# Expert tiles taken in pairs of 256 rows under one weight block, with seven single tiles at the end

### Which function is being tuned?

```python
# x, ctx: (16, 256, 256); wq, wk, wv: (256, 256); Wg: (8, 256); W1, W2: (8, 704, 256); W3: (8, 256, 704)
def xattn(q, c, wq, wk, wv):
    Q, K, V = c @ wq, q @ wk, q @ wv
    return softmax(Q @ K.T) @ V

def experts(x, Wg, W1, W2, W3):                 # x as 4096 rows
    scores = x @ Wg.T                           # 8 experts, the two best are taken
    top, idx = top_k(scores, 2)
    y = einsum('teh,edh->ted', silu(x @ W1[e].T) * (x @ W2[e].T), W3)   # for each expert e
    return sum over the two of top * y[t, idx]

x = x + tanh(g_xattn) * xattn(ctx, layernorm(x), wq, wk, wv)
x = x + tanh(g_ffn) * experts(layernorm(x), Wg, W1, W2, W3)
```

### What was edited?

Two tiles of the same expert become a pair: 32 pairs, then seven single tiles. In a pair each matmul of the gate and up blocks moves 256 rows past its stationary weight block, and each output is still made for 128 rows by 17 matmuls. In a single tile the rows are stationary and the weights move (64, 288 and 352 columns for the gate, twice 352 for the up part), and the hidden values are turned by six f32 transposes before they are split. The PSUM layout changes: gate and up of a pair take five and a half banks, both outputs share one, and the turned rows use the first bank of the gate. The eight first pairs are written out, 16 are in a loop of eight pairs with two turns, and the last eight pairs and the singles are written out. The rows of batches 10 to 15 are normalised and scattered among pairs 0 to 5, one batch for each pair, by the same engines as before; VectorE makes the longer tables for pairs and singles after pair 6. The rows of two tiles are loaded for each pair, and GpSimd still adds one tile at a time.

```diff
+    PAIRS = 32
+    SINGLES = MOE_TILES - 2 * PAIRS
+    SLOTS = PAIRS + SINGLES
+    EARLY = 8
+    LATE_PAIRS = PAIRS - EARLY
+    LATE = 2 * LATE_PAIRS + SINGLES
     AT_STEP = {2: 0, 3: 1, 5: 2, 6: 3, 8: 4, 9: 5, 11: 6, 12: 7, 14: 8, 15: 9}
-    AT_TILE = {1: 10, 3: 11, 6: 12, 8: 13, 11: 14, 13: 15}
+    AT_PAIR = {0: 10, 1: 11, 2: 12, 3: 13, 4: 14, 5: 15}
...
+        xg_t = carve(512, [2, KD, N2]).rearrange("p k c s -> p (k c s)").bitcast(F16).rearrange("p (k h c s) -> p k h c s", k=2, h=2, c=KD)
+        act_g = carve(1536, [KH * N2])
+        hid = carve(3072, [KH * N2])
+        hid_p = [carve(3072 + KH * N2, [2 * H]).bitcast(F16),
+                 w12_in[:].rearrange("p a c h -> p (a c h)")[:, 4 * D:4 * D + 2 * H].bitcast(F16)]
...
+        g_ps = flat_ps[:, 0:KF * N2]
+        gl_ps = flat_ps[0:HL, KF * N2:KH * N2]
+        ul_ps = flat_ps[HL:P, KF * N2:KH * N2]
+        u_ps = flat_ps[:, KH * N2:KM * N2]
+        g1_ps = psum[:, 0:2, 0:HB]
+        u1_ps = psum[:, 2:4, 0:HB]
+        ht_ps = flat_ps[:, 4 * BANK:4 * BANK + KH * P]
+        xt_ps = bank[0].bitcast(F16).rearrange("p (h c s) -> p h c s", h=2, c=KD)
+        y_ps = [bank[6][:, h * D:(h + 1) * D] for h in range(2)]
+        x10_ps = bank[1].rearrange("p (c s) -> p c s", c=KD)
...
+        def over_slots(eng, step, take=lambda i, n: None, planned=lambda: None):
+
+
+            def written(a, b):
+                for i in range(a, b):
+                    step(i, i // 2, i % 4, i % UNROLL, lambda m: 0 <= m < SLOTS)
+            written(-2, 0)
+            take(0, EARLY)
+            written(0, EARLY)
             planned()
-            with eng.Fori(0, turns) as r:
-                take(UNROLL * r + PEELED, UNROLL)
+            with eng.Fori(0, 2) as r:
+                take(UNROLL * r + EARLY, UNROLL)
                 for u in range(UNROLL):
-                    step(UNROLL * r + PEELED + u, UNROLL // 2 * r + (PEELED + u) // 2, (PEELED + u) % 4, u, lambda m: True)
-            take(last, MOE_TILES - last)
-            for i in range(last, MOE_TILES + 2):
-                peeled(i, i - last)
+                    step(UNROLL * r + EARLY + u, UNROLL // 2 * r + (EARLY + u) // 2, u % 4, u, lambda m: True)
+            take(PAIRS - UNROLL, UNROLL)
+            written(PAIRS - UNROLL, PAIRS)
+            take(PAIRS, SINGLES)
+            written(PAIRS, SLOTS + 1)
...
+                if isinstance(i, int) and i == EARLY - 2:
+                    pads()
+                    all_rows()
                 if on(i + 2):
 
                     wait_alone(sp, s_id, i + 1)
-                    at = sp.value_load(row_i[0:1, bass.ds(i + 2, 1)], min_val=0, max_val=E * REGION - P)
-                    sp.dma_start(xg[:, k, :], xs[bass.ds(at, P), :]).then_inc(s_row[k], 16)
-                if isinstance(i, int) and PEELED - E // 2 <= i < PEELED:
-                    for half in range(2):
-                        pad(2 * (i - (PEELED - E // 2)) + half)
-            over_moe_tiles(sp, moe_step, planned=all_rows)
+                    for h, (t, _, _) in enumerate(tiles(i + 2, (k4 + 2) % 4)):
+                        at = sp.value_load(row_i[0:1, bass.ds(t, 1)], min_val=0, max_val=E * REGION - P)
+                        sp.dma_start(xg[:, k, h, :], xs[bass.ds(at, P), :]).then_inc(s_row[k], 16)
+            over_slots(sp, moe_step)
...
+            def add_rows(i, k4):
+
+                for t, half, t8 in tiles(i, k4):
+                    if t8 % 2 == 0:
+                        if not (isinstance(t, int) and t == 0):
+                            pool.wait_ge(s_add[1], 16 * half)
+                    else:
+                        pool.wait_ge(s_add[0], 16 * half + 16)
+                    wait_alone(pool, s_y_copied, t + 1)
+                    pool.indirect_dma_start(
+                        out=out[:, :], out_offset=bass.IndirectOffsetOnAxis(ap=id_s[:, t8:t8 + 1], axis=0),
+                        in_=y_s[:, t8 % 4, :], in_offset=None, compute_op=ALU.add).then_inc(s_add[t8 % 2], 16)
+            for i in range(EARLY):
+                if i + 1 in AT_PAIR:
+                    second_deviations(AT_PAIR[i + 1])
+                    norm_rows(AT_PAIR[i + 1])
+                    low_rows(AT_PAIR[i + 1])
+                if i in AT_PAIR:
+                    scatter(AT_PAIR[i])
+                add_rows(i, i % 4)
...
+            def high(i, k):
+                if pair(i):
+                    act.wait_ge(s_hmul, i + 1)
+                    act.activation(hid_p[k][:, 0:KH * N2], hid, ACT.Copy).then_inc(s_hi, 1)
+                else:
+                    act.wait_ge(s_ht, i - PAIRS + 1)
+                    act.activation(hid_p[k][:, 0:KH * P], ht_ps, ACT.Copy).then_inc(s_hi, 1)
...
             def to_hidden(chunks, e, k):
 
                 for j in chunks:
-                    at = j * P if j < KH else 2 * BANK + (j - KH) * P
                     for q, w_part in enumerate((0, 1)):
                         for c in range(KD):
                             for x_part in range(2 - w_part):
-                                ins = pe.matmul(flat_ps[:, at:at + P], w12[w_part][:, c, bass.ds(e * (2 * H) + j * P, P)],
+                                ins = pe.matmul(flat_ps[:, j * N2:(j + 1) * N2], w12[w_part][:, c, bass.ds(e * (2 * H) + j * P, P)],
                                                 xg_t[:, k, x_part, c, :], start=(q == 0 and c == 0 and x_part == 0),
                                                 stop=(q == 1 and c == KD - 1))
                 return ins
...
+            def to_hidden_rows(dst, at, n, e, k):
+
+                for q, (x_part, w_part) in enumerate(PARTS):
+                    for c in range(KD):
+                        ins = pe.matmul(dst, xg_t[:, k, x_part, c, 0:P], w12[w_part][:, c, bass.ds(e * (2 * H) + at, n)],
+                                        start=(q == 0 and c == 0), stop=(q == len(PARTS) - 1 and c == KD - 1))
+                return ins
...
+            def turn_hidden(i):
+
+                pe.wait_ge(s_hmul, i + 1)
+                for c in range(KH):
+                    at = P + c * P if c < KF else 0
+                    ins = pe.transpose(ht_ps[:, c * P:(c + 1) * P], hid[:, at:at + P], ident[:])
+                ins.then_inc(s_ht, 1)
...
+            def to_output(i, k4, h, e):
+
+                n = N2 if pair(i) else P
+                t, _, t8 = tiles(i, k4)[h]
+                pe.wait_ge(s_lo, i + 1)
+                at_least(pe, s_y_copied, t)
+                parts = [(c, 0, c) for c in range(KH)] + [(c, 1, c) for c in range(KH)] + [(KH + c, 0, c) for c in range(KF)]
+                for q, (c, w_part, r) in enumerate(parts):
+                    ins = pe.matmul(y_ps[t8 % 2], hid_p[k4 % 2][:, c * n + h * P:c * n + (h + 1) * P],
+                                    w3[w_part][:, r, bass.ds(e * D, D)], start=(q == 0), stop=(q == len(parts) - 1))
+                ins.then_inc(s_y, 1)
...
                     if at == 0:
                         turn_probs(B - 1)
+                    at_least(pe, s_silu, i)
+                    at_least(pe, s_h5, i if pair(i) else PAIRS)
+                    pe.wait_ge(s_xgt, i + 1)
+                    if pair(i):
+                        if at == 0:
+                            to_hidden(range(4), expert[u], k)
+                            pe.wait_ge(s_v_copied, B)
+                            to_hidden(range(4, KH), expert[u], k).then_inc(s_g, 1)
+                            values(B - 1)
+                        else:
+                            to_hidden(range(KH), expert[u], k).then_inc(s_g, 1)
+                    else:
+                        to_hidden_rows(g1_ps[:, 0, 0:HL], HM, HL, expert[u], k)
+                        to_hidden_rows(g1_ps[:, 0, HL:HB], 0, HB - HL, expert[u], k)
+                        to_hidden_rows(g1_ps[:, 1, :], HB - HL, HB, expert[u], k).then_inc(s_g, 1)
+                    if at is not None and at - 1 in AT_PAIR:
+                        rank(AT_PAIR[at - 1])
+                        if AT_PAIR[at - 1] == B - 1:
+                            count(B)
+                if on(i - 2) and pair(i - 2):
+                    to_output(i - 2, (k4 - 2) % 4, 1, expert[u - 2])
+                if on(i):
                     at_least(pe, s_hmul, i)
                     if at == 0:
+                        to_hidden(range(KH, KM - 1), expert[u], k)
+                        pe.wait_ge(s_x2, B)
+                        to_hidden(range(KM - 1, KM), expert[u], k).then_inc(s_u, 1)
                         rank(IN_STEPS - 1)
+                    elif pair(i):
+                        to_hidden(range(KH, KM), expert[u], k).then_inc(s_u, 1)
+                    else:
+                        for b in range(2):
+                            ins = to_hidden_rows(u1_ps[:, b, :], H + b * HB, HB, expert[u], k)
+                        ins.then_inc(s_u, 1)
+                    if at in AT_PAIR:
+                        pe.wait_ge(s_silu, i + 1)
```

(166 more changed lines are left out.)

251 lines of the change are left out of this document (106 added, 145 removed).

### Where does the old version spend its time?

How to read it: one execution, slowest core, us unless ns; L and a number is a source line. 1 busy time by engine, 2 the same in 40 slices (tenths; PEclk the granted TensorE clock), 3 DMA queues, 4 the chain that set the end, 5 groups by cost and what they waited for, 6 DMA issues and landing times.

```text
span 791.0 us, 22422 instructions
## 1 busy us (share of the span) xinstructions
PE 706.6 (89%) x7087; PEld 589.9 (75%) x7088; DVE 348.8 (44%) x1025; ACT 346.9 (44%) x577; POOL 290.1 (37%) x277
## 2 busy tenths in 40 slices
PE   6888999887979988899997997999799799799994
PEld 5777888776868777787885885888688688588873
DVE  2687787866525545343332332233233233223331
ACT  3777777654424333344442343344244244334341
POOL 3467688582574666421211212121121121211213
PEclk9999999987988999899998999999899899989998
DMA  8466777641232222332221222122122122212212
GB/s 261 121 212 203 212 219 238 195 145 51 64 78 43 57 57 54 68 80 50 39 40 24 42 38 37 30 36 41 23 39 43 24 36 44 37 22 44 36 31 27
DMA packets 52409, 62.14 MB, mean 79 GB/s; under 512 B 7632, under 2 KB 46160, under 8 KB 52304
## 3 DMA queue, kind: packets, MB, share of 16 engines
q1 hardware_dynamic: 34656, 38.15, 16.4%
q0 software_dynamic: 13296, 18.23, 13.5%
q10 hardware_dynamic: 4352, 4.20, 1.5%
HBM read 36.90 MB, written 23.66 MB: 77 GB/s over the span
## 4 chain that ended last, share of the span: by engine, by line
PE 72%; issue 9%; ACT 5%; DVE 5%; POOL 3%; DMA 3%; SPq 1%; another core or an unknown queue 1%; POOLq 0%; ACTq 0%; DVEq 0%
PE psum L866 47%; PE psum L929 18%; PE psum L760 3%; PE psum L877 2%; DMA w_in<-in_W3T 2%; PE psum L798 1%; DMA w_in<-in_W1T 1%; POOL rstd L525 1%; ACT arena L642 1%; ACT w_hi L677 1%; ACT w_hi L651 1%; ACT w_hi L655 1%; DVE w_lo L962 1%; DVE w_lo L969 1%
## 5 line engine op out<-in xcount | busy, mean ns | idle before, releaser
L866 PE MATMUL psum<-arena,w_hi 128*128 128x128 f16 x3124 | 326.3, 228 | 43.7 <-issue 38.1
L866 PEld LDWEIGHTS psum<-arena,w_hi 128*128 x3124 | 200.3, 101 | 90.9 <-issue 51.2
L866 PE MATMUL psum<-arena,w_lo 128*128 128x128 f16 x1562 | 250.8, 225 | 1.1 <-issue 0.7
L594 POOL DMA_INDIRECT out<-w_in,id_s x71 | 111.1, 1565 | 377.5 <-ACT w_in L734 338.5
L866 PEld LDWEIGHTS psum<-arena,w_lo 128*128 x1562 | 145.8, 100 | 17.6 <-issue 5.1
L1207 DVE SCALAR_TENSOR_TENSOR arena<-psum,h_unit,arena 64x128 f32<-64x128 f32 x71 | 25.3, 357 | 257.6 <-ACT arena L701 257.5
L929 PE MATMUL psum<-w_hi,arena 128*128 x781 | 117.5, 280 | 1.8 <-issue 1.8
L699 ACT ACTIVATE arena<-psum,w_unscale 64x128 f32<-64x128 f32 x71 | 25.6, 360 | 203.9 <-PE psum L866 190.8
L705 ACT ACTIVATE arena<-psum 128x512 f16<-128x512 f16 x71 | 42.4, 597 | 116.6 <-PE psum L877 105.8
L929 PEld LDWEIGHTS psum<-w_hi,arena 128*128 128x128 f16 x781 | 76.0, 98 | 20.9 <-issue 4.9
L1219 DVE SCALAR_TENSOR_TENSOR arena<-psum,h_unit,arena 128x640 f32<-128x640 f32 x71 | 62.8, 884 | 47.4 <-PE psum L866 37.8
(11 more groups left out here) (143 smaller groups left out, 718.2 us busy)
## 6 DMA issues: line engine op xcount, KB each, us to landing
xa<-rows_by_expert SPq DMA_DIRECT2D x71, 136.0 KB
w_in<-in_W1T SPq DMA_DIRECT2D x8, 704.0 KB
w_in<-in_W3T SPq DMA_DIRECT2D x8, 640.0 KB
w_in<-in_W2T SPq DMA_DIRECT2D x8, 640.0 KB
arena<-in_ctxT SPq DMA_DIRECT2D x16, 256.0 KB
xa<-in_x SPq DMA_DIRECT2D x16, 256.0 KB, 5.7
out<-xa ACTq DMA_DIRECT2D x16, 256.0 KB
out<-w_in,id_s POOLq DMA_INDIRECT x71, 3.8
```

The lines of the kernel that those rows point to most:

```text
L594: pool.indirect_dma_start(out=out[:, :], out_offset=bass.IndirectOffsetOnAxis(ap=id_s[:, k4:k4 + 1], axis=0), in_=y_s[:, k4, :], in_offset ...
L866: ins = pe.matmul(flat_ps[:, at:at + P], w12[w_part][:, c, bass.ds(e * (2 * H) + j * P, P)], xg_t[:, k, x_part, c, :], start=(q == 0 and c ...
```

### How long did it take before?

| what | value |
|---|---|
| time, median of 3 runs | 788.33 us (787.86 to 790.71) |
| the profiled execution's own time, and its span | 792.76 us, 791.0 us |
| PE (matmul) busy, share of the span | 706.6 us, 89% |
| DVE busy | 348.8 us, 44% |
| ACT busy | 346.9 us, 44% |
| POOL busy | 290.1 us, 37% |
| share of the chain that ended last: PE, issue | 72%, 9% |
| granted TensorE clock, mean | 0.945 of full speed |
| matmuls of the gate and up blocks | 4,686 of 128 columns |
| matmuls of the output | 1,207 of 256 columns |

### What did the forecast say?

TensorE was taken to bound the 573 us expert stage; pairs 385, singles 51, loop 20 and early stalls 25 sum to 481 us, 92 less, so 788 becomes 696 us, between 678 and 730.

### Faster or slower?

Faster: a run takes 18.3% less time than it did.

The kernel after takes 645.24 us, the median of four runs from 642.28 to 645.72 us, where the kernel before takes 788.11 us in four runs beside them: a ratio of 0.8173 with a 95% interval of 0.8143 to 0.8203. The forecast was 696 us, between 678 and 730, so the kernel is faster by 143 us where 92 were expected.

The account below looks back on a forecast made before the run.

Parts of the forecast that it names:

- TensorE sets the pace from 208 to 781 us, 573 us: Expert stage: TensorE limits the 71 tiles over these 573 us, at 7.31 us a tile.
- 78 ns for a matmul of 128 columns and 116 ns for one of 256, so a pair takes 12.0 us: Steady pairs: 66 matmuls at 116 ns, two outputs and transposes take 12.0 us; 32 pairs take 385 us.
- A single tile takes 7.3 us: Seven single tiles: matmuls about 3.8 us, six f32 transposes 1.3 us, output and turned rows; 51 us for seven.
- 54 us of stalls today, 45 us after: TensorE's waits in the expert stage: 54 us before; after, about 20 us at the loop and 25 us early.
- The loop: Where the loop turns: some 40 us of stalls before; two turns and their way out leave about 20 us.
- The early pairs: Early tiles: 14 us of stalls grow to about 25 us, from GpSimd's late batches and adds and the longer tables.
- A lower clock as the way to the other side: Half clock over a quarter of the pairs adds 96 us, giving 792 us; slower by over 0.5% had chance 0.03.

### Why the kernel is 143 us faster, and why the prediction missed 51 us of it

The main cause: TensorE's sequencer, the part that takes the instructions in order, and not its array, set the pace of the gate and up blocks in the kernel before. For six matmuls of 128 columns it works out four weight addresses from the expert's number, and six matmuls took 0.47 to 0.48 us where they stream in 0.335 us. A pair uses each address for 256 rows, so that the streaming of six matmuls, 0.655 us, is longer than the sequencer's work: 5.69 us a tile in a pair for 7.31 us before, which with the single tiles is 111 us of the 143; the rest is fewer stalls. The proof is in three pairs of runs. With the gate and up addresses fixed, which leaves out the choice of the expert there, and nothing else changed, the kernel before took 654.8 us for 788 us. With only two of the four addresses fixed it took 656.8 us, at 42 instructions of TensorE per us in these blocks for 34 before, so it is not the plain number of instructions either. And with every matmul of 256 rows in the pairs made as two of 128, the new kernel took 654.3 us when both halves shared their addresses, and 713.5 us when they were worked out again for each half. The pace of TensorE without the sequencer's limit is the same in either design: 71 tiles at 5.76 us are 409 us, and 32 pairs at 11.37 us with seven single tiles at 6.33 us are 408 us. The clock is no part of this pace: it was granted in full both in the slow groups of before (345.5 to 350.6 us) and in the steady pairs (410 to 580 us).

One can see it begin in the kernel before, in one of the tiles written out ahead of the loop (TensorE in order of time; each two lines are one group of six):

```profile
345.34 0.39 PE L866 MATMUL psum<-arena,w_hi 128*128 128x128 f16 x4
345.56 0.28 PE L866 MATMUL psum<-arena,w_lo 128*128 128x128 f16 x2
345.67 0.39 PE L866 MATMUL psum<-arena,w_hi 128*128 128x128 f16 x4
345.90 0.28 PE L866 MATMUL psum<-arena,w_lo 128*128 128x128 f16 x2
...
347.02 0.41 PE L866 MATMUL psum<-arena,w_hi 128*128 128x128 f16 x4
347.26 0.32 PE L866 MATMUL psum<-arena,w_lo 128*128 128x128 f16 x2
347.55 0.41 PE L866 MATMUL psum<-arena,w_hi 128*128 128x128 f16 x4
```

The four register operations of the first group ran while the wide output matmuls before it still streamed (344.8 to 345.2 us), and the first groups start 0.33 us apart (345.34 to 345.67); once that lead is used up they start 0.48 to 0.53 us apart (347.02 to 347.55). The profile counts TensorE as busy all the while (5.10 of 5.10 us from 345.50 on), because each matmul's record is 219 ns long and overlaps the next.

Point by point:

- *TensorE sets the pace from 208 to 781 us, 573 us.* The engine is right, the start is wrong: 208 us is the first output matmul, but the first gate matmul ran at 184.7 us. The stage was 596 us long. The forecast let the whole new stage begin at 208 us, and it began at 184.1 us, so 23 us of the gain were left out.
- *78 ns for a matmul of 128 columns and 116 ns for one of 256, so a pair takes 12.0 us.* This is where the mechanism failed. The forecast took the two numbers for what a matmul of each width costs. The four transposes of each tile, also of 128 columns and with a weight load each, took 0.22 us, 55 ns each; that spoke against it and was not used. The 78 ns were the sequencer's work on addresses: without it a matmul of 128 columns takes 55.8 ns. The 116 ns held a wait for the sequencer too: the same output matmuls take 109 ns once it has less to do, and so do those of 256 columns in the pairs. A pair took 11.37 us, and 32 pairs 21 us less than forecast. That the kernel would be much faster came true all the same: twice the rows for each address was the right edit, for a reason that the prediction did not give.
- *A single tile takes 7.3 us.* It took 6.33 us, 7 us less for seven: 3.59 us for 30 matmuls instead of 3.8, and 0.66 us for the six f32 transposes instead of 1.3.
- *54 us of stalls today, 45 us after.* By the right start they were 77 us, and they are 46 us. The second number is near by luck, as its terms miss to both sides. The loop: 20 us forecast, 5.5 us measured. Leaving the loop costs nothing and only the turn back does, of which the old loop had five and not six; with the loop written out the kernel took 639.86 us, 5.4 us less. The early pairs: 25 us forecast with the tables, 32.6 us measured; the mechanism was as told, GpSimd with a late batch and two adds that wait for each other, but its period is 16.65 us against 11.37 us of TensorE. And 8 us at the end of the stage, where the last outputs are made with nothing beside them, had no term.
- *A lower clock as the way to the other side.* It did not happen: the granted clock was 1.00 from 410 to 580 us, with TensorE busy in 170.00 of 170.00 us, and 0.967 on average, for 0.945 before.

The terms add up: 23 us of start, 21 of pairs and 7 of singles, less 1 of stalls, are 50 us; the forecast was 51 us too high. The start weighs as much as the pairs, but it is a miscount of one's own window and not of what the hardware does.

The prediction counted the pauses of the loop but did not say what makes them, and most of the 31 us of fewer stalls is there: five pauses of 27.4 us in all became one. The pauses of 5.4 to 5.7 us came at every turn back of the old loop, whose body is 1,862 instructions of TensorE by the program's listing (waits not counted). With half of the register operations of the gate and up blocks left out, 176 fewer, 1,686, the pause was 0.44 us, and by the profile the instruction queue moved 33 packets where it had moved 86, 1.41 MB in all and so 16 KB each. The new body, 2,224 instructions, pauses again, 3.62 us, but turns back once. The packets suggest that a body above some size is fetched again at each turn back; no run changed the size of the body alone. Behind a pause TensorE also starts slowly: in the kernel before, the granted clock was 0.50, the lower of its two levels (1.2 GHz), from 427.0 to 431.5 us after a pause of 5.67 us, and six matmuls of 128 columns took 0.64 us there. The Trainium skill, "Advanced Engine Details and Errata", section "ISA Cache", gives the instruction cache as 128 KB on TensorE, in lines of 16 KB with 256 instructions each. By that, 2,048 instructions would fit, an estimate from these figures. The packet size agrees. The border seen here, between 1,686 and 1,862 counted without waits, lies somewhat below the estimate; that whole lines and the waits make up the difference is not shown.

The Trainium skill, "TensorE: Matmul & The Clock Gate", section "Back-to-back issue gap", gives a sustained spacing of about 81 ns for 128 columns in a stream of weight loads and matmuls, and N / 2.4 + 2.5 ns for an isolated matmul. The first would have backed the forecast's wrong reading, 78 ns as the cost of a load and a narrow matmul. The runs decide otherwise: 55.8 ns sustained over 66 matmuls with a weight load each, once the addresses are cheap, and 109 ns for 256 columns, both as the second formula has it.

What stays open: how long each register operation holds the sequencer. Taking two of four away brought a group from 0.47 us to 0.335 us or less, so two of them cost at least 0.135 us together, more than the two records of 32 ns; the cost of a weight load or a matmul in the sequencer was not measured by itself.

### What carries over to other kernels?

Where a matmul takes longer than its columns, look for one of the same shape elsewhere in the trace, and count the sequencer's register operations beside it: a block whose address is computed at run time should be used for enough columns to cover the computing, whether in one wide matmul or in two narrow ones that share the registers. Before restructuring, fix the addresses in a throwaway copy and time it: here that one-line edit would have shown 133 us of the 143, about 110 us of it the faster tiles (71 at 5.76 us for 7.31 us) and most of the rest the pauses, as the shorter loop body no longer made TensorE wait. Start a stage at its first instruction on the limiting engine, not at the first result, and look for a pause at each turn back of a long loop; with a smaller body (1,686 instructions of TensorE here) or with the loop written out it was gone or nearly so.

### What did the runs show of the hardware that was not expected?

- Four register operations for six matmuls of 128 columns cost 0.13 us of 0.47; two for six, or four for twelve, cost nothing.
- 128-column matmuls with a weight load each run at 55.8 ns in a row (66 in 3.68 us), so here a weight load hides behind the streaming of 128 columns.
- During wide matmuls that need no register operations the sequencer gets ahead of the array: it ran 12 operations of the next matmuls during 17 matmuls of 256 columns, and eight groups of six then went at 0.33 us each before they fell back to 0.45 us and more.
- A turn back paused TensorE for 5.4 to 5.7 us with a loop body of 1,862 listed instructions, 0.44 us with 1,686, and 3.6 to 5.7 us, not in the order of size, with 2,224 to 3,634; the matmuls behind a pause are slower (36 in 5.77 us instead of 3.93 us), as the granted clock is at half for some of them.
